# Mixture-of-experts tiles moved from a stage of their own into the filling part and the first half of an attention stage, the gates into its second half

## The chip, the cores and the metric

The kernel runs on one core of one Trainium2 chip. The metric is the device time of one execution in microseconds (us); lower is better. Times were taken over three runs before the change.

## What is computed

The input x has 8 sequences of 1024 tokens of width 256. One layer norm feeds two branches. The attention branch has 16 heads of width 16, rotary embeddings, a bias by relative position and a causal softmax. The other branch is a mixture of 8 experts, two of which serve each token. The output adds their product to x.

```python
xn = _layernorm(x, axis=-1)
s = _L0_attn_ref(xn, Wq, Wk, Wv, Wo, rel_emb)     # softmax(q k^T / 4 + bias, causal) v, then @ Wo
g = _silu(_L0_ffn_ref(xn, router_weight, gate_up_proj, down_proj))
x = x + s * g

# in the expert branch
top_v, top_i = jax.lax.top_k(probs, 2)            # of 8 experts, weights scaled to sum 1
gate, up = jnp.split(h @ gu.T, 2, axis=-1)        # per expert, width 256 each
out = jax.nn.silu(gate) * up @ dp.T
acc + w[:, None] * out
```

## The kernel before

The kernel runs four stages, each in a block of its own with a barrier between.

The token stage (`phase_a`) normalizes 8 blocks of 1024 tokens, writes them transposed to DRAM (`xT_dram`), routes each token, and scatters its row twice into expert queues (`xs`) by indirect DMAs from GpSimd (L238). It fills a table `tab` of 136 tiles of 128 rows, each with its row in the queues and its expert. SP meanwhile loads the weights of all 8 experts into SBUF (`for_later`, L200 and L201) and writes rows of the position bias to DRAM.

The expert stage (`phase_b`) runs over the 136 tiles, software pipelined. For each tile SP reads the table and loads x (L524). TensorE transposes it (L581), multiplies by gate and up of the tile's expert (L589), transposes the product h (L599) and multiplies by the down matrix (L607). ScalarE copies the transposed x (L637), takes a tanh for the silu (L644) and copies the transposed h (L651); VectorE multiplies twice (L673, L678) and copies y (L686); GpSimd stores y (L562). SP also loads the tables that the attention stage needs.

The attention stage (`phase_c`) runs over 32 units, each 4 heads of one sequence. A unit's work is spread over four units of time: projections of unit u+3 (`PROJ`, L1039), transposes and the split into bfloat16 parts of unit u+2 (`QKT`; GpSimd L1350 and L1355, ScalarE L1262), the row maxima of unit u+1 (`MAXI`, TensorE L1057, VectorE L1183 and L1188), and the scores of unit u itself. Those are 39 pieces: a matmul into one of three PSUM banks (L1076), a bias added by VectorE (L1213), an exponential by ScalarE (L1274); a piece can't start before the exponential three pieces ahead of it. Twelve weighted sums (`pv`, L1087) stand between them. All other products of TensorE go through a ring of three PSUM banks, and before a bank is taken again its reader must be done (`take`).

What stands where is written out by `plan(u)`: a list of 50 own steps (`OWN`, pieces and weighted sums), with the other items put in ahead of a given step (`MAX_AT`, `QKT_AT`, `PROJ_AT`, `P1_AT`, `GATE_AT`). TensorE, VectorE and ScalarE all walk through this list, each taking its part in order. Three shorter lists (u = -3 to -1) fill the pipeline. The units run as 4 units written out, a loop of 6 turns with 4 units each, and 4 units written out.

GpSimd has an order of its own in each unit: it gathers the two expert rows of 256 tokens with four indirect DMAs (`gather`, L1370), multiplies the context by the softmax sums (`norm`, L1397), does the two steps of `split`, weights and adds the expert rows (`gate`, L1379, L1385), waits for ScalarE's tanh (L1281, at step 30), finishes the gate (L1388, L1390), and rotates queries and keys (`rope`, L1336 to L1343, two halves). SP stores the context (L980), loads the stacks of bfloat16 parts (L969), the maxima (L975) and x (L959), and stores the gate (L1001), in that order and each behind a wait.

The output stage (`phase_d`) multiplies the context by Wo and the gate and adds x.

Of the kernel before, what the change touches and what calls it, by code (L numbers as in the profile page):

```python
# [19 lines left out]
F32 = mybir.dt.float32  # L20
# [45 lines left out]
def phase_a(nc, x, cst, ffn, att, xs, xT_dram, slots_dram, dl_dram, fvec_dram, frow_dram, tab, unused):  # L66

    with ExitStack() as ctx:
# [83 lines left out]
        dummy_done = sem("dummy_done")  # L152

# [15 lines left out]
        def _(sp):  # L169
# [21 lines left out]
            load(1, 1)  # L191
            sp.wait_ge(f_ready, 1)
# [5 lines left out]
            def for_later(blk):  # L198

                sp.dma_start(ffn["wgu"][:, bass.ds(blk, 1)], cst["wgu"][:, bass.ds(blk, 1)]).then_inc(ffn["loaded"], 16)  # L200
                sp.dma_start(ffn["wd"][:, bass.ds(blk, 1)], cst["wd"][:, bass.ds(blk, 1)]).then_inc(ffn["loaded"], 16)  # L201
                share = 2 * H // B
                sp.dma_start(frow_dram[bass.ds(blk * share, share)],
                             fvec_dram[bass.ds(blk * share, share), :].unsqueeze(1).to_broadcast([share, P, NREL])
                             ).then_inc(f_stored, 16)

            sp.wait_ge(f_stored, 16)
            with sp.Fori(0, B // 2 - 1) as i:
                for j in range(2):
                    blk = i * 2 + j  # L210
                    store(blk, j)
                    sp.wait_ge(xn_ready, blk * T + T)
                    load(blk + 2, j)
                    for_later(blk)
            for j in range(2):
                store(B - 2 + j, j)
                for_later(B - 2 + j)
            for j in range(2):
                sp.wait_ge(xT_stored[j], 16 * (B // 2))
                sp.wait_ge(slot_stored[j], 32 * (B // 2))  # L220
            sp.wait_ge(f_stored, 16 + 16 * B)
# [3 lines left out]
        def _(pool):  # L225
            nc.gpsimd.memset(zero[:], 0.0).then_inc(zero_ready, 1)
            nc.gpsimd.iota(pcol[:], [[0, 1]], channel_multiplier=1,
# [18 lines left out]
            pool.wait_ge(zero_ready, 1)  # L246
            pool.wait_ge(pad_ready, 1)
# [219 lines left out]
def phase_b(nc, cst, ffn, att, frow_dram, xT_dram, xs, ys, tab):  # L467

    U = 4
    with ExitStack() as ctx:  # L470
        def sb(name, shape, dt=F32):
            return ctx.enter_context(nc.sbuf_tensor("b_" + name, shape, dt))

        def sem(name):
            return ctx.enter_context(nc.semaphore("b_" + name))

        ps = ctx.enter_context(nc.psum_tensor("b_ps", [P, 8, 512], F32))
        xt_ps, gu_ps, ht_ps, y_ps = (ps[:, 2 * n:2 * n + 2] for n in range(4))
        wgu, wd, ident = ffn["wgu"], ffn["wd"], att["ident"]
        xt = sb("xt", [P, U, D])  # L480
        xT = sb("xT", [P, 2, KD, P])
        th = sb("th", [P, 2, F])
        ga = sb("ga", [P, 2, F])
        h = sb("h", [P, 2, F])
        hT = sb("hT", [P, 2, KD, P])
        y = sb("y", [P, 2, D])

        x_loaded = [sem(f"x_loaded{n}") for n in range(U)]
        xT_psum = sem("xT_psum")
        xT_ready = sem("xT_ready")  # L490
        gu_psum = sem("gu_psum")
        th_ready = sem("th_ready")
        ga_ready = sem("ga_ready")
        h_ready = sem("h_ready")
        hT_psum = sem("hT_psum")
        hT_ready = sem("hT_ready")
        y_psum = sem("y_psum")
        y_ready = sem("y_ready")
        y_stored = [sem(f"y_stored{n}") for n in range(2)]
        far_zero = sem("far_zero")  # L500

        def fixed(t):
            return isinstance(t, int)

        def loop(eng, body):

            for j in range(U):
                body(0, j)
            with eng.Fori(1, NX // U - 1) as i:
                for j in range(U):  # L510
                    body(i, j)
            for j in range(U):
                body(NX // U - 1, j)

        block = ctx.enter_context(nc.Block())

        @block.sync
        def _(sp):
            def body(i, j):
                t = i * U + j  # L520
                if not fixed(t) or t >= U:
                    sp.wait_ge(xT_psum, t - U + 1)
                row = nc.sync.value_load(tab[0:1, 0, bass.ds(t, 1)], min_val=0, max_val=NROW - P)
                sp.dma_start(xt[:, j, :], xs[bass.ds(row, P), :]).then_inc(x_loaded[j], 16)  # L524

            skewed = (frow_dram.rearrange("n p r -> n (p r)")[:, P - 1:P - 1 + P * (NREL - 1)]
                      .rearrange("n (p r) -> n p r", p=P))
            assert NX // U - 2 >= H  # L530

            def tables(h):

                sp.dma_start(att["bias"][:, bass.ds(h, 1), :].rearrange("p o r -> p (o r)"),
                             skewed[bass.ds(2 * h, 1), :, 0:WB].rearrange("o p r -> (o p) r")
                             ).then_inc(att["loaded"], 16)
                sp.dma_start(att["biasT"][:, bass.ds(h + 1, 1), :].rearrange("p o r -> p (o r)"),
                             skewed[bass.ds(2 * h + 1, 1), :, 0:2 * P].rearrange("o p r -> (o p) r")
                             ).then_inc(att["loaded"], 16)

            for j in range(U):
                body(0, j)

            for dst, name in ((att["wqkv"], "wqkv"), (att["cos"], "cos"), (att["sin"], "sin")):
                sp.dma_start(dst[:], cst[name]).then_inc(att["loaded"], 16)
            sp.dma_start(att["xT"][:], xT_dram[0]).then_inc(att["loaded"], 16)
            with sp.Fori(1, H + 1) as i:
                for j in range(U):
                    body(i, j)
                tables(i - 1)  # L550
            with sp.Fori(H + 1, NX // U - 1) as i:
                for j in range(U):
                    body(i, j)
            for j in range(U):
                body(NX // U - 1, j)

        @block.gpsimd
        def _(pool):
            def body(i, j):
                t = i * U + j  # L560
                pool.wait_ge(y_ready, t + 1)
                pool.dma_start(ys[bass.ds(t * P, P), :], y[:, j % 2, :]).then_inc(y_stored[j % 2], 16)  # L562

            nc.gpsimd.memset(att["biasT"][:, 0, :], 0.0).then_inc(far_zero, 1)
            loop(pool, body)
            pool.wait_ge(far_zero, 1)
            for n in range(2):
                pool.wait_ge(y_stored[n], 16 * (NX // 2))

        @block.tensor  # L570
        def _(pe):
            M = nc.tensor
            pe.wait_ge(ffn["loaded"], 16 * 2 * E)

            def transpose_x(i, jj):
# [1104 lines left out]
```

## Time and profile before

| what | value |
|---|---|
| median of three runs | 2111.69 us (2111.18 to 2116.74) |
| the profiled execution, its own time | 2113.51 us |
| its span | 2111.7 us |
| TensorE busy | 1761.2 us, 83% |
| VectorE busy | 1513.8 us, 72% |
| ScalarE busy | 1056.6 us, 50% |
| GpSimd busy | 952.2 us, 45% |
| DMA, mean | 104 GB/s |

The span runs from the first to the last instruction of the profiled execution. Busy time of an engine is the union of its instructions; matmuls are pipelined, so a busy TensorE is not TensorE at its peak. Each stage has its own limit, so the shares over the whole span say little; the windows by stage and the instructions in order of time within one attention unit say more.

### The profile page before, as it was taken

The numbers are of one execution on the slowest core, as the hardware profiler recorded it, in microseconds if no ns is written. First come the engines' busy times: TensorE is split into PE (matmuls) and PEld (weight loads), VectorE is DVE, ScalarE is ACT, GpSimd is POOL, SyncE is SP. The second block draws the span as 40 slices with busy tenths as digits, with TensorE's granted clock in tenths as the row PEclk, the third lists the DMA queues.
The fourth block names the chain that finished last, engine by engine and source line by source line (L and its number), as shares of the span: only waits on it lengthen the run. The fifth ranks groups of instructions, "written<-read, shape, count | busy, mean of one in ns | idle before, by whom it ended". The sixth has DMA issues, their size and how long they took to land. (4 is left out here: it accounts for less than half of the span.)

```text
span 2111.7 us, 41982 instructions
## 1 busy us (share of the span) xinstructions
PE 1761.2 (83%) x10133; PEld 941.6 (45%) x10134; DVE 1513.8 (72%) x4710; ACT 1056.6 (50%) x2307; POOL 952.2 (45%) x1018
## 2 busy tenths in 40 slices
PE   4352699999996898998898899899889889988767
PEld 3351366666664343444444344444344444442255
DVE  5565233333436899898899889889899888989445
ACT  1010233333332366766676666576667667666522
POOL 2776211111115356556456556546545655553200
PEclk8555799999997799999999999999999999999889
DMA  5775333322223443443363353344345344433099
GB/s 180 253 275 195 130 112 105 107 91 86 88 82 53 55 83 69 72 83 65 62 100 55 69 96 57 68 88 70 62 82 81 52 89 73 64 64 59 26 321 326
DMA packets 178699, 219.04 MB, mean 104 GB/s; under 512 B 60567, under 2 KB 136602, under 8 KB 176460
## 3 DMA queue, kind: packets, MB, share of 16 engines
q1 hardware_dynamic: 159308, 164.84, 36.1%
q0 software_dynamic: 19200, 51.93, 7.0%
q8 instruction: 85, 1.39, 0.3%
q14 instruction: 106, 0.87, 0.2%
HBM read 95.70 MB, written 76.69 MB: 82 GB/s over the span
## 5 line engine op out<-in xcount | busy, mean ns | idle before, releaser
L1274 ACT ACTIVATE c_prob<-c_ps 128x512 f32<-128x512 f32 (+2 forms) x1248 | 646.2, 568 | 250.9 <-DVE c_ps L1213 226.3
L1076 PE MATMUL c_ps<-c_qst,c_kst 99*128 99x512 bf16 (+3 forms) x1536 | 437.7, 337 | 38.2 <-ACT c_prob L1274 25.1
L1213 DVE TENSOR_TENSOR c_ps<-c_ps,att_bias 128x240 f32<-128x240 f32 (+2 forms) x896 | 379.7, 437 | 109.9 <-PE c_ps L1076 100.9
L1057 PE MATMUL c_ps<-c_kst,c_qst 96*128 96x512 bf16 (+3 forms) x1536 | 419.6, 341 | 35.8 <-issue 18.8
L1183 DVE CUSTOM_DVE_ANT_1 c_ps<-c_ps,att_biasT 128x512 f32<-128x512 f32 x600 | 408.0, 707 | 17.0 <-PE c_ps L1057 14.3
L1087 PE MATMUL c_ps<-c_prob,c_vst 128*32 128x512 f32 (+3 forms) x3072 | 330.0, 502 | 44.4 <-ACT c_prob L1274 42.6
L1076 PEld LDWEIGHTS c_ps<-c_qst,c_kst 99*128 99x128 bf16 x1536 | 135.4, 98 | 393.9 <-ACT c_prob L1274 197.6
L589 PE MATMUL b_ps<-ffn_wgu,b_xT 128*128 x544 | 258.4, 598 | 0.8 <-ACT b_xT L637 0.4
L673 DVE SCALAR_TENSOR_TENSOR b_ga<-b_th,b_ps 128x256 f32<-128x256 f32 x136 | 57.2, 421 | 275.5 <-ACT b_th L644 275.5
L562 POOL DMA_DIRECT2D tiles_y<-b_y x136 | 73.5, 540 | 349.4 <-DVE b_y L686 349.0
L1057 PEld LDWEIGHTS c_ps<-c_kst,c_qst 96*128 96x128 bf16 x1536 | 140.0, 99 | 173.1 <-DVE c_mp L1183 51.8
L1188 DVE TENSOR_REDUCE c_mp<-c_ps 128x1 f32<-128x384 f32 (+3 forms) x352 | 216.8, 632 | 0.0
L1039 PE MATMUL c_ps<-att_wqkv,att_xT 128*128 128x192 f32 x1024 | 192.0, 333 | 5.5 <-PEq L470 5.4
L1039 PEld LDWEIGHTS c_ps<-att_wqkv,att_xT 128*128 128x128 f32 x1024 | 178.7, 195 | 18.8 <-issue 5.8
L1183 DVE CUSTOM_DVE_ANT_0 c_ps<-c_ps,att_biasT 128x256 f32<-128x256 f32 (+2 forms) x424 | 163.3, 428 | 23.0 <-PE c_ps L1057 21.2
L1350 POOL TENSOR_TENSOR c_rest<-c_rest,c_part 128x512 f32<-128x512 f32 x64 | 73.9, 1155 | 219.8 <-ACT c_rest L1257 219.8
L238 POOL DMA_INDIRECT queue_x<-a_xn,a_slot x128 | 124.8, 975 | 83.9 <-issue 38.5
L1370 POOL DMA_INDIRECT c_y<-tiles_y,c_row_now x128 | 123.4, 964 | 58.8 <-issue 32.8
L644 ACT ACTIVATE b_th<-b_ps 128x256 f32<-128x256 f32 x136 | 52.1, 383 | 189.0 <-PE b_ps L589 189.0
L1183 DVE DVE_READ_ACCUMULATOR2_ANT c_mp<- 128x1 f32 x1024 | 142.2, 139 | 0.0
L607 PE MATMUL b_ps<-ffn_wd,b_hT 128*128 x544 | 139.9, 380 | 0.5 <-ACT b_hT L651 0.5
L1087 PEld LDWEIGHTS c_ps<-c_prob,c_vst 128*32 128x32 f32 x3072 | 60.8, 108 | 150.9 <-ACT c_prob L1274 87.0
(142 smaller groups left out, 2223.5 us busy)
## 6 DMA issues: line engine op xcount, KB each, us to landing
c_qst<-c_part SPq DMA_DIRECT2D x192, 128.0 KB, 4.6
c_kst<-c_part SPq DMA_DIRECT2D x192, 128.0 KB, 5.8
b_xt<-queue_x SPq DMA_DIRECT2D x136, 128.0 KB, 2.1
tiles_y<-b_y POOLq DMA_DIRECT2D x136, 128.0 KB, 2.2
a_xb<-in_x SPq DMA_DIRECT2D x8, 1024.0 KB, 6.3
xT<-a_xT SPq DMA_DIRECT2D x8, 1024.0 KB, 12.0
att_xT<-xT SPq DMA_DIRECT2D x8, 1024.0 KB, 5.8
gate<-c_z SPq DMA_DIRECT2D x32, 256.0 KB
```

The costliest lines, as they stand in the source:

```text
L238: nc.gpsimd.indirect_dma_start(xs[:, :], bass.IndirectOffsetOnAxis(ap=slot[:, j, c * T + t:c * T + t + 1], axis=0), xn[:, j, t, :], None). ...
L589: ins = M.matmul(gu_ps[:, j % 2, :], xT[:, j % 2, k, :], wgu[:, bass.ds(e, 1), k, :].rearrange("p o n -> p (o n)"), start=(k == 0), stop=( ...
L607: ins = M.matmul(y_ps[:, j % 2, 0:D], hT[:, j % 2, k, :], wd[:, bass.ds(e, 1), k, :].rearrange("p o n -> p (o n)"), start=(k == 0), stop=( ...
L1039: ins = M.matmul(bank[:, t * 256:t * 256 + 3 * G * HD], xT[:, k, (2 * p + t) * P:(2 * p + t + 1) * P], wqkv[:, k, j % NG, :], start=(k == ...
L1057: ins = M.matmul(bank[:, c:c + keys], qst[0:KROWS, j % NG, h, qt * P:(qt + 1) * P], kst[0:KROWS, j % NG, h, k0:k0 + keys], start=True, sto ...
L1076: ins = M.matmul(st_ps[q % NS][:, at:at + e - c], kst[0:KROWS + MROWS, j, h, kt * P:(kt + 1) * P], qst[0:KROWS + MROWS, j, h, kt * P + c:k ...
L1087: ins = M.matmul(o_ps[32 * h:32 * h + 32, c0:c1], vst[:, g, kt, h, :], prob[:, (kt * G + h) % PS, c0 - kt * P:c1 - kt * P], start=(kt == 0 ...
L1183: ins = V.tensor_tensor_reduce(out=scores, in0=scores, in1=table, scale=1.0, scalar=LOWEST, op0=ALU.add, op1=ALU.max, accum_out=out[:, h, ...
L1188: ins = V.tensor_reduce(out[:, :, 1], bank, AX.X, ALU.max)
L1213: V.tensor_tensor(near, near, bias[:, j * G + h:j * G + h + per, 0:w], ALU.add).then_inc(biased, 1)
L1274: nc.scalar.activation(prob[:, at:at + per, c:e], st_ps[q % NS][:, 0:per * (e - c)].rearrange("p (h k) -> p h k", h=per), ACT.Exp).then_in ...
L1370: nc.gpsimd.indirect_dma_start(y[:, c, t, :], None, ys[:, :], bass.IndirectOffsetOnAxis(ap=row_now[:, c, t:t + 1], axis=0)).then_inc(y_loa ...
```

## The change

The expert stage goes. Its tiles are worked in pairs within the attention stage: one pair each in the filling parts -3 and -2, two in -1, and four in each of the units 0 to 15 (`FFN_BASE`, `FFN_AT`), 68 pairs in all. The three products and two transposes of a pair take banks of the ring. Weights are no longer kept for all experts; SP reads the table and loads those of each tile into two buffers. SP now walks through the same plan as the other engines.

The gathers and gates, one in each of 32 units before, run two in each of the units 16 to 31, with ScalarE's tanh at steps 30 and 43. GpSimd's order there is gather, norm, split, gate, gather, half the rotation, gate, the other half. The buffers of gate and pair are shared (`shared`). The tables of the rotation are stored once and broadcast over the four heads. The context is multiplied in place, and the transposed sums use the buffer `rest`. The tables of the attention stage, and the projection weights, are loaded in the token stage, and VectorE waits for the bias tables of each group of heads on a semaphore of its own.

```diff
 # token stage
-                sp.dma_start(ffn["wgu"][:, bass.ds(blk, 1)], cst["wgu"][:, bass.ds(blk, 1)]).then_inc(ffn["loaded"], 16)
-                sp.dma_start(ffn["wd"][:, bass.ds(blk, 1)], cst["wd"][:, bass.ds(blk, 1)]).then_inc(ffn["loaded"], 16)
...
+            for h in range(H):
+                sp.dma_start(att["biasT"][:, h + 1, :], skewed[2 * h + 1, :, 0:2 * P]).then_inc(att["tables"][h // G], 16)
+                sp.dma_start(att["bias"][:, h, :], skewed[2 * h, :, 0:WB]).then_inc(att["tables"][h // G], 16)
...
-def phase_b(nc, cst, ffn, att, frow_dram, xT_dram, xs, ys, tab):
...
 # the plan of the attention stage
-        GATE_AT = 30
+        STACK_AT = (17, 21, 26)
+        CTX_AT = 9
+        GATE_AT = (30, 43)
...
+        FIRST = {-3: (0,), -2: (1,), -1: (2, 3)}
+        FFN_BASE = (0, 10, 20, 30)
+        FFN_AT = (("load", 0), ("x", 3), ("load_d", 3), ("gu0", 6), ("gu1", 8), ("h", 11), ("y", 13), ("store", 15))
+        FFN_RING = ("x", "gu0", "gu1", "h", "y")
...
+            if u == -3:
+                return (ffn(0, "load") + ring(PROJ) + ffn(0, "x", "load_d", "gu0", "gu1", "h", "y", "store"))
+            if u == -2:
+                return (ffn(0, "load") + ring(QKT) + [("stack", 0)] + ffn(0, "x", "load_d")
+                        + [("p1", 0), ("p1", 1), ("stack", 1)] + ffn(0, "gu0", "gu1") + [("stack", 2)]
+                        + ring(PROJ) + ffn(0, "h", "y", "store"))
+            return (ffn(0, "load", "x", "load_d", "gu0", "gu1", "h", "y", "store") + ffn(1, "load")
+                    + ring(QKT) + [("stack", 0)] + ffn(1, "x", "load_d")
+                    + [("p1", 0), ("p1", 1), ("stack", 1)] + ffn(1, "gu0", "gu1") + [("stack", 2)]
+                    + ffn(1, "h", "y", "store") + ring(MAXI[:12]) + ring(PROJ) + ring(MAXI[12:])
+                    + [("ring", ("mT",)), ("m",)])
...
+            if u < NF:
+                for k, base in enumerate(FFN_BASE):
+                    todo += [(base + at, ffn_step(k, name)) for name, at in FFN_AT]
+                todo.append((30, ("ring", ("skip",))))
+            else:
+                todo += [(GATE_AT[0], ("gate", 0)), (GATE_AT[1], ("gate_store", 0)), (GATE_AT[1], ("gate", 1))]
...
 # SP
+            def ffn_load(m):
...
+                if later(m, 1):
+                    sp.wait_ge(fT_ready, m * 2 - 1)
+                for a in range(2):
+                    sp.dma_start(fx[:, a, :], xs[bass.ds(rows[a], P), :]).then_inc(fx_loaded, 16)
+                for a in range(2):
+                    if later(m, 1):
+                        sp.wait_ge(fh_ready, m * 2 - 1 + a)
+                    sp.dma_start(wgu[:, a], cst["wgu"][:, bass.ds(which[a], 1)].rearrange("p o k n -> p (o k) n")
+                                 ).then_inc(wgu_loaded[a], 16)
...
 # TensorE
+                elif name == "y":
+                    pe.wait_ge(fT_ready, m * 2 + 2)
+                    for a in range(2):
+                        pe.wait_ge(wd_loaded[a], m * 16 + 16)
+                        for k in range(KD):
+                            ins = M.matmul(bank[:, a * D:(a + 1) * D], fT[:, a, k, :], wd[:, a, k, :],
+                                           start=(k == 0), stop=(k == KD - 1))
                 else:
...
+                    pe.wait_ge(fT_ready, m * 2 + 1)
+                    pe.wait_ge(wgu_loaded[a], m * 16 + 16)
+                    for k in range(KD):
+                        ins = M.matmul(bank, fT[:, a, k, :], wgu[:, a, k, :], start=(k == 0), stop=(k == KD - 1))
...
 # VectorE
+            def swiglu(m, a, bank):
+
+                v.wait_ge(fth_ready, m * 2 + a + 1)
+                V.scalar_tensor_tensor(out=fth[:, a, :], in0=fth[:, a, :], scalar=1.0, in1=bank[:, 0:F],
+                                       op0=ALU.add, op1=ALU.mult).then_inc(fga_ready, 1)
+                v.wait_ge(fga_ready, m * 2 + a + 1)
+                V.tensor_tensor(fh[:, a, :], bank[:, F:2 * F], fth[:, a, :], ALU.mult).then_inc(fh_ready, 1)
...
 # GpSimd
             def body(u):
-                gather(u)
                 if later(u, 1):
-                    norm(u - 1, u == 1 if isinstance(u, int) else False)
+                    norm(u - 1)
+                split(u + 2)
+                rope(u + 3)
+
+            def body_gate(u):
+                g = u * 2 - 2 * NF
+                gather(g)
+                norm(u - 1)
                 if not (isinstance(u, int) and u + 2 >= NU):
                     split(u + 2)
-                gate(u, 0)
-                gate(u, 1)
+                gate(g, 0)
+                gate(g, 1)
+                gather(g + 1)
                 if not (isinstance(u, int) and u + 3 >= NU):
-                    rope(u + 3)
+                    rope(u + 3, (0,))
+                gate(g + 1, 0)
+                gate(g + 1, 1)
+                if not (isinstance(u, int) and u + 3 >= NU):
+                    rope(u + 3, (1,))
```

## Rows read from the trace of the kernel before

**Rows 1.** By stretch: length, busy us of PE, PEld, DVE, ACT, POOL; clock; DMA.

```profile
1445.64:1485.04 39.40, 35.65 (x241) 16.76 (x241) 35.94 (x114) 27.18 (x57) 23.23 (x25) 1.00 0.42 69
...
651.50:719.60 68.10, 47.76 (x172) 29.34 (x173) 55.63 (x130) 13.10 (x37) 38.58 (x40) 0.65 0.42 56
719.60:1366.00 646.40, 577.44 (x3840) 271.14 (x3844) 572.87 (x1790) 434.32 (x894) 368.62 (x366) 0.98 0.42 72
1366.00:2006.00 640.00, 565.63 (x3706) 254.53 (x3705) 551.50 (x1725) 424.03 (x861) 336.62 (x332) 0.96 0.39 68
```

**Rows 2.** TensorE's gate-up group from 240 to 420: count, then busy us, mean ns.

```profile
L589 PE MATMUL b_ps<-ffn_wgu,b_xT 128*128 x237 | 112.0, 594 | 0.5 <-ACT b_xT L637 0.4
```

**Rows 3.** TensorE in order of time: start us, us, instruction, idle before and its releaser.

```profile
1364.98 1.03 PE L1057 MATMUL c_ps<-c_kst,c_qst 96*128 96x128 bf16 x6 [3.43 <-issue]
...
1450.54 0.88 PE L1076 MATMUL c_ps<-c_qst,c_kst 99*128 99x512 bf16 x2 [0.43 <-ACT c_prob L1274]
...
1483.56 0.64 PE L1087 MATMUL c_ps<-c_prob,c_vst 128*32 128x256 f32 x8 [0.72 <-ACT c_prob L1274]
```

**Rows 4.** Groups over the whole span: count, busy us, mean ns, then idle before.

```profile
L673 DVE SCALAR_TENSOR_TENSOR b_ga<-b_th,b_ps 128x256 f32<-128x256 f32 x136 | 57.2, 421 | 275.5 <-ACT b_th L644 275.5
L644 ACT ACTIVATE b_th<-b_ps 128x256 f32<-128x256 f32 x136 | 52.1, 383 | 189.0 <-PE b_ps L589 189.0
L637 ACT COPY b_xT<-b_ps 128x256 f32<-128x256 f32 x136 | 50.6, 372 | 140.6 <-PE b_ps L581 140.6
...
L1336 POOL TENSOR_TENSOR c_ra<-c_qkf,att_cos 128x512 f32<-128x512 f32 x64 | 81.3, 1271 | 90.4 <-ACT c_qkf L1248 89.9
L1397 POOL TENSOR_TENSOR c_cn<-c_oc,c_rs 128x512 f32<-128x512 f32 x32 | 34.1, 1065 | 46.5 <-ACT c_oc L1290 46.1
```

**Rows 5.** GpSimd in order of time within one attention unit.

```profile
1445.64 0.18 POOL L1362 CAST c_row_now<-c_yrow 128x4 uint32 x1
...
1450.58 0.95 POOL L1370 DMA_INDIRECT c_y<-tiles_y,c_row_now  x1 [0.30 <-issue]
...
1463.96 2.28 POOL L1355 TENSOR_TENSOR c_part<-c_rest,c_part 128x512 bf16<-128x512 f32 x2 [2.92 <-ACT c_part L1262]
1466.20 1.89 POOL L1379 TENSOR_TENSOR c_y<-c_y,c_w_now 128x1024 f32<-128x1024 f32 x1
1468.26 1.28 POOL L1385 TENSOR_TENSOR c_z<-c_y 128x512 f32<-128x512 f32 x1 [0.16 <-POOL c_y L1379]
...
1473.15 1.28 POOL L1390 TENSOR_TENSOR c_z<-c_z,c_y 128x512 f32<-128x512 f32 x1
...
1477.11 1.28 POOL L1343 TENSOR_TENSOR c_qkf<-c_ra,c_rb 128x512 f32<-128x512 f32 x1
```

**Rows 6.** ScalarE in order of time, same unit: the tanh, two exponentials near step 43.

```profile
1471.11 0.62 ACT L1281 ACTIVATE c_y<-c_z 128x512 f32<-128x512 f32 x1
...
1479.34 0.87 ACT L1274 ACTIVATE c_prob<-c_ps 128x384 f32<-128x384 f32 x2 [0.47 <-DVE c_ps L1213]
```

**Rows 7.** SP's DMA issues in order of time: start us, us, line, transfer, count.

```profile
225.39 3.70 SPq L524 DMA_DIRECT2D b_xt<-queue_x  x4
...
1444.71 2.60 SPq L975 DMA_DIRECT2D c_qst<-c_mpart  x3
```

**Rows 8.** DMA issues by line: count, KB each, median us from issue to landing.

```profile
b_xt<-queue_x SPq DMA_DIRECT2D x136, 128.0 KB, 2.1
...
att_xT<-xT SPq DMA_DIRECT2D x8, 1024.0 KB, 5.8
```

**Rows 9.** The filling part in order of time: VectorE's last table, TensorE's first pieces.

```profile
682.37 0.30 DVE L1161 COPY c_yw<-c_w 128x64 f32<-128x64 f32 x2
...
719.59 1.01 PE L1076 MATMUL c_ps<-c_qst,c_kst 99*128 99x512 bf16 x2 [0.99 <-DMA c_qst<-c_mpart]
```

**Rows 10.** The end of the token stage in order of time: SP and GpSimd.

```profile
189.19 0.69 SPq L203 DMA_DIRECT2D bias_rows<-bias_by_distance  x1
...
219.66 0.98 POOL L249 DMA_INDIRECT queue_x<-a_zero,a_padi  x1 [0.30 <-issue]
```

More of the change, by code:

```diff
@@ L891, in plan @@
             out = []
             for n in range(len(OWN) + 1):
-                here = [("ring", it) for at, it in todo if at == n]
-                if n == 0 and (not fixed or u >= 1):
-                    ring_here = len(here)
+                here = [st for at, st in todo if at == n]
+                if n == 0 and u >= 1:
+                    ring_here = sum(st[0] == "ring" for st in here)
                     for at, step in reversed([*zip(END_AT, ("last", "back", "norm"))]):
@@ L898, in plan @@
                 out += here
-                if n == P1_AT and any(it in QKT for _, it in todo):
-                    out += [("p1", 0), ("p1", 1)]
-                if n == GATE_AT:
-                    out.append(("gate",))
-                out += [("step", *st) for st in OWN[n:n + 1]]
-            return [st[1:] if st[0] == "step" else st for st in out]
-        plans = {u: plan(u) for u in [*range(START, 1), 1, NU - 3, NU - 2, NU - 1]}
-        def plan_of(u):
-            return plans[u if isinstance(u, int) and u in plans else 1]
@@ L926, in bank_no @@
-        def bank_no(u, r):
-            return ring_no(u if isinstance(u, int) else 1, r) % NR
+                out += OWN[n:n + 1]
+            if u < NU - 1:
+                out.append(("m",))
+            if u >= NF:
+                out.append(("gate_store", 1))
+            return out
+        plans = {u: plan(u) for u in range(START, NU)}
+        ring_seq = [(u, st[1]) for u in range(START, NU) for st in plans[u] if st[0] == "ring"]
+        first_no = {u: next((n for n, (w, _) in enumerate(ring_seq) if w == u), len(ring_seq))
+                    for u in range(START, NU)}
@@ new lines, in ring_len, with filled, full_no, bank_no @@
+        def ring_len(rep):
+            return sum(st[0] == "ring" for st in plans[rep])
+        def filled(n):
+            return sum(it[0] != "skip" for _, it in ring_seq[:n])
+        def full_no(u, rep, r):
+            n = filled(first_no[rep] + r)
+            if isinstance(u, int):
+                return n
+            per = filled(first_no[rep] + ring_len(rep)) - filled(first_no[rep])
+            return u * per + (n - rep * per)
+        def bank_no(rep, r):
+            return (first_no[rep] + r) % NR
@@ L1162, in _ @@
                               w[:].rearrange("p b (j t) -> p b j t", t=TU)).then_inc(yrow_ready, 1)
-            v.wait_ge(att["loaded"], 16 * NW)
             def maxi(u, j, it, bank):
+                if it == MAXI[0] and not later(u, NG):
+                    v.wait_ge(att["tables"][u], 16 * 2 * G)
                 kind, qt, h0, per, k0, keys = it
```

619 lines of the change are left out of this document (272 added, 347 removed).

## Prediction, made before the changed kernel was run

> **What bounds the kernel now.** I read the windows by stage first, then one attention unit engine by engine, then the rows of the expert stage, then the queues at the seams. The kernel is four stages in a row. The token stage ends near 225 us, where the first load of the expert stage stands [rows 7]; the expert stage lasts to 651.5; the attention stage has a filling part of 68.1 us and two halves of 16 units, 646.4 and 640.0 us [rows 1]; the output stage takes the rest. In the expert stage TensorE is the bound: 237 records of the gate-up line in 180 us, four to a tile, make 59.25 tiles, or 3.04 us a tile [rows 2]. In an attention unit of 39.40 us VectorE is busy 35.94 and TensorE 35.65, ScalarE 27.18 and GpSimd 23.23 [rows 1]. VectorE and TensorE are thus both nearly full, and that is what the reader is to see: an attention unit offers an expert step at most 39.40 - 35.65 = 3.75 us of idle TensorE, where the expert stage needed 3.04 us for each of 136 tiles. A part of that idle time is not free either: at the end of a unit the weighted sums wait for ScalarE's exponentials (0.72 us in one row, and more such waits follow it), and once in four units the loop turns, 3.43 us in which TensorE has nothing to issue [rows 3]. 646.4 over 16 is 40.4 us a unit with the turn, against 39.40 without: 1.0 us a unit.
>
> I make the sum against the profiled execution: its span is 2111.7 us, its own time 2113.5, the median of the runs 2111.69; they agree within 2 us, so the span is taken for the median.
>
> **Term 1, the expert stage goes.** The first load of the expert stage is issued at 225.39 [rows 7], the attention stage begins at 651.5 [rows 1]: 426.1 us removed, with its barrier, GpSimd's stores of y and the table reads of TensorE.
>
> **Term 2, 64 of 68 pairs in the first 16 units.** A pair is two tiles with the same transposes and matmuls as before, so 2 x 3.04 = 6.1 us of TensorE, and four pairs a unit are 24.3. Added to the busy 35.65 that is 60.0 us. From below: busy time counts the tails of matmuls before each wait, and about 2.5 us of those would be filled, so 57.5 us. From above: the waits that remain. I add 1.5 us: the idle 3.75 us of today shrink, since VectorE is no longer late, but the waits at the unit's end stay, and one is new. The loads of a unit's first pair stand on SP behind the three loads of the maxima, which begin at 1444.71 and take 2.60 us [rows 7]. Then come four table reads and two issues, by the 3.70 us for four loads with a read each about 0.9 us a load and so some 3 us, and a landing of 2.1 us [rows 7, 8]: about 1452.4. The fourth piece of that unit, before which x now stands, starts at 1450.54 [rows 3], so TensorE, which works in order, waits 1 to 2 us for x, and with it the pieces behind it. The other pairs are asked for ten steps ahead and cost nothing as long as a weight load lands within some 7 us; 1 MB lands in 5.8 [rows 8]. So a unit is 61.5, with the turn 62.5, and 16 are 1000 us instead of 646.4: **+354**. On the other engines the pair hides: VectorE gets per pair four operations of 0.42 and a copy of at most 0.84 us, so at most 10.1 a unit, ScalarE two tanh of 0.38 and two copies of twice 0.37, 9.0 a unit [rows 4]; 46 and 36 us, both under 61.5. If TensorE were not the cover, VectorE's 46 us would be the floor of the unit. The bounds of a unit are 57.5 (nothing waits) and 68 (below).
>
> **Term 3, the last 16 units carry two gates each.** GpSimd works in order, and here its order decides. Today, counted from the first copy of a unit at 1445.64: the gather ends at 5.9, the second split starts at 18.3, the weighted rows start at 20.6, z is ready at 23.9, ScalarE's tanh ends at 26.1, the gate is done at 28.8 [rows 5, 6]. In the changed order a second gather follows (5.9 us by the same rows: 34.7), then half a rotation (1473.15 + 1.28 to 1477.11 + 1.28, so 4.0: 38.7), then weighting and adding (3.3: 42.0) [rows 5]. ScalarE meets the second tanh at step 43, between the third and the fourth exponential of width 384, which by the last of these rows is at 1479.8, or 34.2 after the start [rows 6]. So ScalarE waits 7.8 us there. Behind it on ScalarE stand the exponentials of the last five pieces; TensorE's next weighted sum needs the first of them, and VectorE's additions need TensorE: three engines stand. While they stand, VectorE finishes the two maxima that it has in its banks, so about 0.8 us come back. I take +7.0 for 13 units and +5 for the last three, which have no rotation between: **+106**. From below it is +0.6 (the tanh alone) if the chain came in time, from above +8.5. The second half rotation ends some 4.0 us after the second gate, about 2 us into the next unit, where nothing needs it for ten steps more.
>
> The rotation now multiplies by a broadcast table in runs of four, which no row shows. Nearest are the plain 128x512 product, 1.271 us, and the broadcast one with runs of 16, 1.065 [rows 4]; I keep 1.27, because the runs here are shorter, and bound the half rotation at 0.4 us less and, if short runs cost as much as the broadcast saves, 0.4 more: 5 us either way over 13 units, and nothing in the first half, where GpSimd waits anyway. The Trainium skill (GPSIMD Engine Reference, section 3.1) says that both operands of a two-input operation share one read port, which makes some 2.6 cycles an element whatever they are; by that the rotation stays at 1.27 and the sum as it is, by the row of the broadcast product it would be 5 us less.
>
> **Term 4, the filling part.** Four pairs run in a row with what fills the pipeline, one step behind the other on TensorE. Before, the first piece comes at 719.59, 68.1 us after the start, and VectorE's tables are done at 682.7 [rows 9]; the first pair's product of gate and up must wait for them, and the second projection, the rotation and the splits now stand behind it in TensorE's order. I cost a pair by its chain: two loads to land (about 3 to 6), TensorE 6.1, two copies of 0.74, tanh 0.38, four operations of 0.42, the copy of y and the hops between, 14 to 17 us; four are 56 to 68, of which some 10 lie beside splits and rotations: **+52**. The bounds are 24 (TensorE's time alone) and 70. The clock is low in this stage, 0.65 of full speed on average [rows 1], as TensorE stands most of it. The Trainium skill (TensorE: Matmul & The Clock Gate, Part 1) says the throttled level is the default and activity releases it, which speaks against putting dense matmuls between waits; by it the four pairs would take up to 49 us of TensorE instead of 24, by the row 24.3 / 0.65 = 37, and 13 us of that are within the upper bound.
>
> **What counts nothing.** SP's 32 table loads at the end of the token stage come after its last issue there at 189.19; even at 0.9 us each they end near 218, before GpSimd's last scatter at 219.66 [rows 10]. If the bias rows were late, the attention stage would start up to 5 us later. The context multiplied in place and the transposed sums in the rest buffer add waits on things finished half a unit before. The output stage is not touched.
>
> **Sum.** 2111.7 - 426.1 + 354 + 106 + 52 = 2197.6; I forecast **2197 us**, 4% slower. The idea fails in this reckoning because the expert tiles move from a stage where TensorE was full to one where it has under 4 us a unit to give, and what it gives is spent on the filling part and on GpSimd's chain.
>
> **Rivals.** (a) Overlap as drawn: TensorE's waits vanish (58.5 with the turn, 936 us, +290), the filling costs only TensorE's time (+24), and ScalarE finds the second z ready (+0.6 x 16 = 10). 2111.7 - 426.1 + 290 + 24 + 10 = 2010. For it: VectorE, the bound of a unit, has room in the first half. Against it: GpSimd would have to be 7.8 us faster over operations whose rows hardly vary. (b) Only the second gate is hidden, the rest as forecast: 2197 - 96 = 2101, at the edge of no change. (c) The other way, worse: the weights. A unit loads eight times 768 KB and moves 2 MB of x and y beside the present load, DMA share 0.42 [rows 1]. If landing times double from 5.8 us [rows 8], gate-up waits 1.5 us in each of four pairs: units of 68.5, 2197 + 96 = 2293. It decides from the point where 1 MB takes longer than about 7 us, since the buffers of a pair come free only about eight steps before they are used again.
>
> **How the numbers follow.** The forecast's mechanism (both TensorE full and the second tanh late) gets 0.67, with its own range 2130 to 2255 from the bounds of terms 2 to 4; (a) 0.11, (b) 0.12, (c) 0.10. About what a measurement of this kernel can tell from no change is 0.3%, 2105 to 2118. Faster: (a), 0.05 of (b) = 0.16; the same: 0.05 of (b) = 0.05; slower: the rest, 0.79. The range leaves out (a) and the upper part of (c): 2075 to 2275.
>
> **What would show it.** In the changed kernel: units of the first half at 61 to 63 us with TensorE busy over 0.95, VectorE near 0.75; in the second half about 47 us, with ScalarE's second tanh released by GpSimd's z after 6 to 8 us and TensorE's weighted sum waiting behind it; the first piece near 345 us. The prediction is wrong if the second tanh finds its z ready, if a unit of the first half comes under 59 us, or if the weights hold up gate-up.

## The result, and the profile after

The changed kernel takes 2445.55 us (median of four runs, 2433.23 to 2449.39) against 2111.43 before: a ratio of 1.157, 95% interval 1.152 to 1.161. The forecast was 2197 us in a range up to 2275: slower was right, the size was not. The profiled execution has a span of 2447.4 us.

The windows by stage of the changed kernel come first (columns as in [rows 1]): the part ahead of the first unit, the output stage, the first 16 units, the last 16, one unit of the last 16 and one of the first 16.

```profile
225.00:360.00 135.00, 82.57 (x240) 43.62 (x238) 54.53 (x150) 18.61 (x46) 28.95 (x31) 0.65 0.33 83
...
2340.00:2447.00 107.00, 76.42 (x391) 61.48 (x389) 54.46 (x129) 24.44 (x65) 1.06 (x1) 0.91 0.96 319
...
356.45:1553.00 1196.55, 1029.81 (x5372) 521.82 (x5373) 724.01 (x2126) 551.15 (x1132) 202.94 (x207) 0.96 0.50 142
1553.00:2340.00 787.00, 610.44 (x3708) 272.29 (x3706) 556.54 (x1726) 432.24 (x879) 487.56 (x497) 0.84 0.37 71
...
1603.30:1653.20 49.90, 39.77 (x242) 18.55 (x241) 36.46 (x115) 27.72 (x58) 32.34 (x33) 0.84 0.44 91
800.70:875.76 75.06, 64.67 (x339) 32.99 (x337) 45.18 (x136) 34.60 (x71) 12.78 (x13) 0.95 0.49 138
```

Against the forecast: the first 16 units take 1196.6 us instead of 1000, the last 16 take 787 instead of 746 (640 of [rows 1] and 106), the part ahead of them ends some 15 us late, the output stage is where it was. 197 + 41 + 15 is 253 of the 250 us between the forecast and the span. So four fifths of the miss lie in the first half. There TensorE is busy 64.67 of 75.06 us, VectorE 45.18: no engine is full, and 10.4 us of TensorE's idle time are to be explained.

The waits of TensorE from 432 to 1500, some 14 units, say on what it stands (us in total, times, longest):

```profile
PE c_ps L933 <- DMA c_shared<-queue_x: 35.8, 13, 3.5
PE c_ps L962 <- DVE c_shared L1157: 18.6, 28, 0.7
PE c_ps L939 <- DVE c_mp L1111: 16.4, 29, 0.9
PE c_ps L1010 <- ACT c_prob L1224: 16.2, 26, 0.7
PE c_ps L970 <- DVE c_shared L1157: 12.9, 15, 0.9
...
PE c_ps L953 <- DMA c_wgu<-in_wgu: 3.1, 4, 1.4
```

The longest is the first pair's rows (line 933 transposes them). Next come many short ones that end on VectorE: line 1157 is the second operation of the expert activation, line 1111 the maxima. TensorE's steps take turns in the three banks of the ring, so a step waits until the step three places before it has been read. VectorE, in turn, stands for ScalarE's tanh (line 1251) ahead of the first operation of each activation, eight times and 15.2 us in the unit from 800.70 to 875.76:

```profile
DVE c_shared L1154 <- ACT c_shared L1251: 15.2, 8, 3.0
```

The weights come near the end of the list. In order of time, TensorE in one unit:

```profile
807.42 1.12 PE L933 MATMUL c_ps<-att_ident,c_shared 128*128 128x128 f32 x4 [3.24 <-DMA c_shared<-queue_x]
...
810.04 3.28 PE L953 MATMUL c_ps<-c_wgu,c_fT 128*128 128x512 f32 x4
...
813.81 1.88 PE L953 MATMUL c_ps<-c_wgu,c_fT 128*128 128x512 f32 x4
...
817.41 0.66 PE L970 MATMUL c_ps<-att_ident,c_qkf 128*128 128x128 f32 x4 [0.90 <-DVE c_shared L1157]
...
1638.71 0.38 PE L980 MATMUL c_ps<-c_kst,c_qst 96*128 96x512 bf16 x1
1646.65 1.51 PE L1010 MATMUL c_ps<-c_prob,c_vst 128*32 128x384 f32 x8 [7.57 <-ACT c_prob L1224]
```

After the wait of 3.24 us the first product of gate and up takes 3.28 us, the second, of the same shape, 1.88. The granted clock tells why: 0.50 from 807.4 to 810.0 and 0.55 from there to 813.2, nearly all at the lower of TensorE's two levels (1.2 of 2.4 GHz), and 1.00 from 813.2 on. The last two rows are of a unit of the second half, where the same happens behind a stall of 7.57 us: 0.50 from 1646.6 to 1653.0. What causes that stall is on ScalarE, and on GpSimd ahead of it (the rows that answer to [rows 5, 6]):

```profile
1645.59 0.63 ACT L1231 ACTIVATE c_shared<-c_shared 128x512 f32<-128x512 f32 x1 [7.65 <-POOL c_shared L1358]
```

```profile
1637.70 0.95 POOL L1344 DMA_INDIRECT c_shared<-tiles_y,c_row_now  x1 [0.30 <-issue]
1638.66 1.10 POOL L1306 TENSOR_TENSOR c_ra<-c_qkf,att_cos 128x512 f32<-128x512 f32 x1
...
1642.24 1.89 POOL L1353 TENSOR_TENSOR c_shared<-c_shared,c_w_now 128x1024 f32<-128x1024 f32 x1
1644.30 1.26 POOL L1358 TENSOR_TENSOR c_shared<-c_shared 128x512 f32<-128x512 f32 x1 [0.17 <-POOL c_shared L1353]
```

The tanh waits 7.65 us for the second z, which GpSimd makes after the second gather and half a rotation.

### The profile page after: what moved, and what is told of

It is laid out like the page before. It is cut to its first block and busy times, and to the rows that moved or that the text cites. A ratio compares the mean times of both kernels' runs of the same rounds, so it can differ in the third digit from the quotient of the medians.

```text
span 2447.4 us, 40355 instructions
## 1 busy us (share of the span) xinstructions
PE 1884.9 (77%) x10133; PEld 978.2 (40%) x10133; DVE 1509.0 (62%) x4642; ACT 1050.4 (43%) x2171; POOL 857.8 (35%) x882
## 5 line engine op out<-in xcount | busy, mean ns | idle before, releaser
L1010 PE MATMUL c_ps<-c_prob,c_vst 128*32 128x512 f32 (+3 forms) x3072 | 350.4, 531 | 163.0 <-ACT c_prob L1224 158.3
L999 PE MATMUL c_ps<-c_qst,c_kst 99*128 99x512 bf16 (+3 forms) x1536 | 454.7, 349 | 19.0 <-ACT c_prob L1224 11.4
L980 PE MATMUL c_ps<-c_kst,c_qst 96*128 96x512 bf16 (+3 forms) x1536 | 436.6, 351 | 35.1 <-issue 14.4
L953 PE MATMUL c_ps<-c_wgu,c_fT 128*128 128x512 f32 x544 | 289.6, 659 | 18.4 <-DMA c_wgu<-in_wgu 9.2
L1306 POOL TENSOR_TENSOR c_ra<-c_qkf,att_cos 128x512 f32<-128x512 f32 x64 | 70.1, 1096 | 507.5 <-ACT c_qkf L1197 506.8
L1154 DVE SCALAR_TENSOR_TENSOR c_shared<-c_shared,c_ps 128x256 f32<-128x256 f32 x136 | 57.3, 421 | 290.9 <-ACT c_shared L1251 290.9
L953 PEld LDWEIGHTS c_ps<-c_wgu,c_fT 128*128 128x128 f32 x544 | 106.8, 209 | 134.7 <-issue 108.3
L1248 ACT COPY c_fT<-c_ps 128x512 f32<-128x512 f32 x136 | 80.5, 592 | 167.0 <-PE c_ps L933 136.6
L946 PE MATMUL c_ps<-c_wd,c_fT 128*128 128x256 f32 x544 | 139.2, 400 | 7.8 <-issue 5.8
L1344 POOL DMA_INDIRECT c_shared<-tiles_y,c_row_now x128 | 123.5, 965 | 59.8 <-issue 33.4
```

What stands on the lines that cost most here:

```text
L946: ins = M.matmul(bank[:, a * D:(a + 1) * D], fT[:, a, k, :], wd[:, a, k, :], start=(k == 0), stop=(k == KD - 1))
L953: ins = M.matmul(bank, fT[:, a, k, :], wgu[:, a, k, :], start=(k == 0), stop=(k == KD - 1))
L980: ins = M.matmul(bank[:, c:c + keys], qst[0:KROWS, j % NG, h, qt * P:(qt + 1) * P], kst[0:KROWS, j % NG, h, k0:k0 + keys], start=True, sto ...
L999: ins = M.matmul(st_ps[q % NS][:, at:at + e - c], kst[0:KROWS + MROWS, j, h, kt * P:(kt + 1) * P], qst[0:KROWS + MROWS, j, h, kt * P + c:k ...
L1010: ins = M.matmul(o_ps[32 * h:32 * h + 32, c0:c1], vst[:, g, kt, h, :], prob[kt % 2][:, h, c0 - kt * P:c1 - kt * P], start=(kt == 0), stop= ...
L1344: nc.gpsimd.indirect_dma_start(y[:, c, t, :], None, ys[:, :], bass.IndirectOffsetOnAxis(ap=row_now[:, c, t:t + 1], axis=0)).then_inc(y_loa ...
```

## The experiments

**The theory.** The first half is late by (i) the wait for the first pair's rows and the clock behind it, (ii) banks of the ring that VectorE holds, on top of TensorE's own work; the second half by GpSimd's order. **Rivals:** the weights loaded per tile hold up the first half; VectorE's chain and not TensorE's work sets the unit; the stall of the second half only moves. Times are medians; the period of a unit is taken from SP's first load of the maxima in each unit, as in these rows of the changed kernel after units 0, 3 and 14 (74.9 us a unit from the first to the last):

```profile
430.02 1.83 SPq L824 DMA_DIRECT2D c_qst<-c_mpart  x3
...
649.26 1.20 SPq L824 DMA_DIRECT2D c_qst<-c_mpart  x2
...
1478.30 1.23 SPq L824 DMA_DIRECT2D c_qst<-c_mpart  x2
```

**1. The first pair's rows loaded early.**

```diff
-                    todo += [(base + at, ffn_step(k, name)) for name, at in FFN_AT]
+                    todo += [(base + at, ffn_step(k, name)) for name, at in FFN_AT
+                             if not (name == "load" and k == 0 and u >= 1)]
+                if u + 1 < NF:
+                    todo.append((42, ("ffn", MU, "load")))
-        LOOPS = ((1, NF // NG), (NF // NG, B - 1))
+        LOOPS = ((1, NF // NG - 1), (NF // NG - 1, NF // NG), (NF // NG, B - 1))
```

> The load of the first pair's rows of the next unit is issued at step 42 of the unit before, in units 1 to 15, instead of at step 0 of its own unit; nothing else moves. Theory (the first half is late because TensorE stands 2.4 to 3.2 us per unit for that load and then works at the lower clock for the next steps): both go, 6 to 7 us per unit, 15 units: about 2345 us (-100). If only the wait itself counts and the clock comes back by itself: 15 x 2.8 = -42, about 2403. Rival (weights or VectorE hold the unit and the load's wait is only where the slack shows): the wait moves to the next step, 2440 to 2450.

2382.32 us, -63. One unit of it by the windows, then the same load after units 0 and 14:

```profile
845.99:916.09 70.10, 62.22 (x338) 31.71 (x338) 44.97 (x134) 34.37 (x71) 12.76 (x14) 1.00 0.54 148
```

```profile
426.45 1.20 SPq L827 DMA_DIRECT2D c_qst<-c_mpart  x2
...
1416.04 1.83 SPq L827 DMA_DIRECT2D c_qst<-c_mpart  x3
```

The wait is gone from the list and the clock is 1.00. The period falls from 74.9 to 70.7, by 4.2 us, of which the wait itself was 35.8 / 14 = 2.6. The clock behind it is the nearest account of the other 1.6, as the first product alone took 1.40 us longer at the lower level; no run parts the two. The theory had put 6 to 7 on both; 4.2 is what they were worth. The unit also shows TensorE's own work at the full clock: 62.2 us, with 7.9 us idle beside it.

**2. The weights almost not loaded.**

```diff
-                    sp.dma_start(wgu[:, a], cst["wgu"][:, bass.ds(which[a], 1)].rearrange("p o k n -> p (o k) n")
+                    cols = slice(0, 2 * F if isinstance(m, int) else 8)
+                    sp.dma_start(wgu[:, a, :, cols], cst["wgu"][:, bass.ds(which[a], 1), :, cols].rearrange("p o k n -> p (o k) n")
```

and the same for the second weight.

> In units 4 to 15 only 8 columns of each weight row are loaded, so most of the weights are left out of the load (the matrix products run at full size over what the tile holds). Rival (the weights, loaded per tile, hold up the first half by their traffic or their landing): the 12 units lose 10 us or more each, about 2325 us or below. Theory (the weights are hidden; only 3.1 us of TensorE's waits in 15 units end on them): no more than 1 us per unit, 2433 to 2449 us.

2438.87 us (two runs, 2427.98 and 2449.77, one on either side of the changed kernel's four): no difference in time is shown. In the trace, that of the faster run, the DMA share of units 4 to 14 falls from 0.50 to 0.28, no wait of TensorE there ends on the weights any more, and the period is 74.1 us against 75.4. So the weights cost at most some 1.3 us a unit, a little over the theory's bound, not the 10 of the rival.

**3. VectorE's activation almost left out.**

```diff
+                w = F if isinstance(m, int) else 8
-                V.scalar_tensor_tensor(out=fth[:, a, :], in0=fth[:, a, :], scalar=1.0, in1=bank[:, 0:F],
+                V.scalar_tensor_tensor(out=fth[:, a, 0:w], in0=fth[:, a, 0:w], scalar=1.0, in1=bank[:, 0:w],
-                V.tensor_tensor(fh[:, a, :], bank[:, F:2 * F], fth[:, a, :], ALU.mult).then_inc(fh_ready, 1)
+                V.tensor_tensor(fh[:, a, 0:w], bank[:, F:F + w], fth[:, a, 0:w], ALU.mult).then_inc(fh_ready, 1)
```

> In units 4 to 15 VectorE's two operations of the expert layer's activation run on 8 of 256 columns, so most of the hidden values are left out; the products of TensorE stay. Theory (ring banks that wait for this pair of operations and for the maxima behind it on VectorE cost about 5 us per unit): TensorE's waits that end on the activation's lines vanish in these units and 3 to 5 us per unit go, 12 units: 2385 to 2410 us. Rival (VectorE has slack here, the x load and TensorE's own work set the unit): under 1 us per unit, 2433 to 2449.

2404.5 us, -41: 3.2 us a unit by the periods (75.4 to 72.1). The waits on this pair of operations go: in units 4 to 14 they fall from 35.1 us in all to 2.4, by 3.0 us a unit, nearly all of what the unit gained. What is left in the list is mostly of the units that were not edited (waits of TensorE, 432 to 1500, this kernel):

```profile
PE c_ps L962 <- DVE c_shared L1158: 6.6, 18, 0.7
...
PE c_ps L970 <- DVE c_shared L1158: 2.5, 3, 0.8
```

So VectorE, 60% busy, does hold TensorE up: as it has time to spare, it does so by when its operations end and not by their sum.

**4. TensorE's expert products halved**, on top of experiment 1:

```diff
-                    for k in range(KD):
-                        ins = M.matmul(bank, fT[:, a, k, :], wgu[:, a, k, :], start=(k == 0), stop=(k == KD - 1))
+                    kd = KD if isinstance(m, int) else KD // 2
+                    for k in range(kd):
+                        ins = M.matmul(bank, fT[:, a, k, :], wgu[:, a, k, :], start=(k == 0), stop=(k == kd - 1))
```

and the same for the second product.

> On top of the early load (2382.3 us): in units 4 to 15 the expert products of TensorE run over half of their contraction, so half of those sums is left out; the transposes, the loads and all work of the other engines stay. That takes 4 pairs of two products of 0.94 us and one of 1.0 us, about 11.5 us, from TensorE's 62.2 us of a 70.1 us unit. Theory (TensorE's own work is what sets these units): nearly all of it comes back, 9 to 11.5 us per unit, 12 units: 2245 to 2275 us. Rival (the chain from product to tanh to VectorE and back to the ring's bank sets them): the waits grow by what the work loses, under 4 us per unit, above 2335.

2310.78 us, -72, between the two. The reason is a slip in the edit's reach: the loop of a single turn, units 12 to 15, kept its full products (8.59 us of gate-up work from 822 to 883, 15.43 from 1207 to 1277), so it holds for the eight units 4 to 11 only. One of them:

```profile
822.22:883.37 61.15, 52.08 (x306) 25.61 (x307) 44.85 (x134) 33.95 (x71) 12.80 (x14) 1.00 0.64 169
```

TensorE's work fell from 62.2 to 52.1 us, the unit from 70.1 to 61.2. Over the eight units the period fell by 8.9 of the 10.1 us taken away: 88% comes back. TensorE's idle time in the unit rose from 7.9 to 9.1 us, so little of the gain is lost to waits. TensorE's own work sets these units, and the waits come on top of it.

**5. The ring's steps spread**, on top of experiment 1:

```diff
-        QKT_AT = (10, 14)
-        PROJ_AT = (18, 26, 39, 44)
+        QKT_AT = (12, 15)
+        PROJ_AT = (17, 25, 37, 44)
```

and one block of maxima from step 11 to 12.

> On top of the early load (2382.3 us): four projections and two transposes of q and k stand one or two steps off, so that fewer ring steps come two places behind an expert product, and one block of maxima moves one step; the work is the same. Theory (the 5.4 us of TensorE's waits per unit that end on VectorE are a matter of order): 1 to 2 us per unit, 16 units: 2350 to 2366 us. Rival (VectorE must wait for each tanh in its own order, wherever the ring steps stand): within 8 us of 2382.

2409.3 us, 27 slower than experiment 1: neither expected it. The period of the first half rose by 1.0 us, that of the second, where these steps move too, by 1.2. In units 4 to 14 the waits on the activation fell from 3.2 to 2.3 us a unit, and a new one on ScalarE's copy, 0.7 us, stands ahead of the products (waits of TensorE, 432 to 1500):

```profile
PE c_ps L983 <- DVE c_shared L1160: 13.1, 30, 0.6
PE c_ps L983 <- DVE c_mp L1114: 12.3, 29, 0.4
...
PE c_ps L956 <- ACT c_vst L1201: 9.8, 15, 0.7
```

The edit was drawn for a wait on the step two places before; the ring has three banks, so it is the step three places before that counts. By that count two projections and a transpose did leave their place behind an activation, but other steps, blocks of maxima and the transposes of the first pair's h, came to stand there. TensorE's busy time also rose, by 0.8 us a unit; why stays open, and so does whether some order has few waits, as only this one was tried.

**6 to 8. The second half: ScalarE's tanh later, GpSimd's rotation later, both.**

```diff
-                todo += [(GATE_AT[0], ("gate", 0)), (GATE_AT[1], ("gate_store", 0)), (GATE_AT[1], ("gate", 1))]
+                todo += [(GATE_AT[0], ("gate", 0)), (GATE_AT[1], ("gate_store", 0)), (49, ("gate", 1))]
```

```diff
                 gather(g + 1)
-                if not (isinstance(u, int) and u + 3 >= NU):
-                    rope(u + 3, (0,))
                 gate(g + 1, 0)
                 gate(g + 1, 1)
                 if not (isinstance(u, int) and u + 3 >= NU):
-                    rope(u + 3, (1,))
+                    rope(u + 3)
```

> Only ScalarE's second tanh of the last 16 units moves, from step 43 to step 49; GpSimd's order stays. The kernel with both moves took 2327.7 us, 118 below the changed kernel. Theory (the stall is ScalarE's place in line: exps of the scores stand behind the tanh; moving it later lets them pass): 5 us per unit, 13 units, about 2380 us (2365 to 2395), and the rest of the 118 needs the other move. Rival (GpSimd's order alone matters; the tanh only reports it): under -20, above 2425.

> Only GpSimd's order in the last 16 units moves: both halves of the rotation come after the second gate; ScalarE's second tanh stays at step 43. Theory: the second z comes earlier by the half rotation of 3.6 us, the wait of 7.65 us becomes 4.0, 13 units: -47, with the clock after a shorter wait up to -65, 2380 to 2400 us. Rival (the half rotation only fills time in which GpSimd waits for a transfer): under -10, above 2435.

> In the last 16 units both halves of the rotation come after the second gate on GpSimd, and ScalarE's second tanh stands at step 49 instead of 43. Theory (the second tanh waits 7.65 us in every unit for the second z, which GpSimd makes only after half a rotation, and TensorE then works at the lower clock for a while): the wait goes, 13 units fall from 49 to 42 us, about 2345 us (-100; -90 to -115). Rival (GpSimd itself is the bound of these units, with its 31 us of busy work and its descriptors): the wait moves to a later reader of GpSimd, under -30, above 2415.

The tanh alone: 2350.93 us, -95. The rotation alone: 2422.7, -23. Both: 2327.68, -118, the sum of the two. With both the period is 42.2 us instead of 50.1, and the tanh waits less than 1 us:

```profile
1675.38 0.63 ACT L1231 ACTIVATE c_shared<-c_shared 128x512 f32<-128x512 f32 x1 [0.91 <-POOL c_shared L1358]
```

The tanh's place was thus most of it, more than either side expected of it (65 at most 80). The rotation gave less than its 3.6 us a unit, 23 / 13 = 1.8, for a reason that its trace shows, GpSimd in the kernel with this edit alone:

```profile
1679.06 0.95 POOL L1344 DMA_INDIRECT c_shared<-tiles_y,c_row_now  x1 [0.30 <-issue]
1681.90 1.89 POOL L1353 TENSOR_TENSOR c_shared<-c_shared,c_w_now 128x1024 f32<-128x1024 f32 x1 [1.90 <-DMA c_shared<-tiles_y,c_row_now]
```

Without the rotation between them, the weighting waits 1.90 us for the gather to land. The half rotation had covered that, so taking it out brings 3.6 - 1.9 = 1.7 us.

**9 and 10. The part ahead of the units.** Each pair's load issued one pair earlier; and, in another kernel, VectorE's constant fill and tables behind the first activation.

```diff
-                return (ffn(0, "load") + ring(QKT) + [("stack", 0)] + ffn(0, "x", "load_d")
-                        + [("p1", 0), ("p1", 1), ("stack", 1)] + ffn(0, "gu0", "gu1") + [("stack", 2)]
+                return (ring(QKT) + [("stack", 0)] + ffn(0, "x", "load_d")
+                        + [("p1", 0), ("p1", 1), ("stack", 1)] + ffn(0, "gu0", "gu1") + [("stack", 2)] + ffn(1, "load")
```

and so for the other two turns of this part.

> In the part ahead of the first unit each pair's load is issued one pair earlier, ahead of the second half of the pair before; nothing in the units moves. Theory (TensorE's waits for rows at 256.9, 282.2 and 304.4, 19.2 us in all, are exposed): -15 to -19, 2427 to 2431 us. Rival (other waits in this part, VectorE's 13.2 us ahead of the activation among them, set its end): under -5, 2440 or more.

```diff
                                 swiglu(mac(u, it[1]), 0 if it[2] == "gu0" else 1, bank)
+                                if isinstance(u, int) and u == START and it[2] == "gu1":
+                                    ahead()
```

where ahead() holds the fill and the tables, which stood ahead of the steps.

> VectorE's constant fill of 13.7 us and its preparation of the tables, 6.3 us, come behind the first pair's activation instead of ahead of it; nothing else moves. Theory (TensorE's 13.2 us of wait at 243.9 us are the place of the first activation in VectorE's line): -10 to -13, 2432 to 2436 us. Rival (the part ahead of the units ends on the chain of the projections, the rotation on GpSimd and the stacks, so that the wait is only moved): under -4, 2441 or more.

The early loads: 2433.52 us, -12, with runs (2424.66 to 2436.34) that just overlap those of the changed kernel; the theory had -15 to -19, the rival under -5. The part takes 110.6 us from its first load to the first load of maxima, where the nine kernels that left it unedited take 124.1 to 134.5. The other one: 2456.48 us, +11. The wait is only moved, as the rival had it (2441 or more), and grows in moving (waits of TensorE, 225 to 365):

```profile
PE c_ps L933 <- DMA c_shared<-queue_x: 37.1, 3, 24.4
```

The fill now delays VectorE's copy of the first pair's y to 261.01; SP, in order, stands at the store of that y until 261.72, and the load of the second pair's rows is behind it, at 264.79. A wait of 13.2 us for the first activation and one of 6.4 for the second pair's rows became one of 24.4.

**11 and 12. What paid, together** (experiments 1, 8 and 9), and the same with the fill behind the copy of the first y and the tables behind that of the second.

> All that paid together: the early load of the first pair's rows (-63 by itself), both moves of the last 16 units (-118 by itself) and the loads of the part ahead of the units one pair earlier (about -15 to -19). The three lie in different stretches, so they should add: 2245 to 2255 us. If one shifts a wait into another's stretch: 2265 to 2300. Either way above the kernel before, by over 130 us: what is left is the extra 12 us per unit of TensorE's own time and the ring's waits.

> The best of these kernels (2244.3 us: early load, both moves of the last 16 units, loads ahead of the units one pair earlier) with VectorE's constant fill of 13.7 us behind the copy of the first pair's result, and its preparation of the tables behind the copy of the second pair's. In the kernel with both ahead of that copy TensorE's wait only moved, from 13.2 us for the first activation to 24.4 us for the second pair's rows, whose load stands behind the store of that copy. Theory (the part ahead of the units is late by VectorE's place for work that nobody waits for): -8 to -13, 2231 to 2236 us. Rival (this part ends on the chain of the projections, rotation and stacks, and any order of VectorE gives the same end): 2241 to 2247.

2244.27 us, some 8 below the sum of the parts (2252), a ratio of 1.061 (1.058 to 1.064): still 131 us above the kernel before, 2113.63 on that chip. The last one: 2238.51 us beside 2108.51 before on its chip, the same ratio of 1.061: no change shown. In the one trace of each, the part ahead of the units takes 106.5 us instead of 110.6. Most of TensorE's wait on the activation went from the first pair to the second, where a projection now stands 10.8 us.

## Why the prediction was wrong

**The bound was right.** The expert tiles left a stage where TensorE was full for units where it has under 4 us to give, and experiment 4 shows it: a microsecond of TensorE's work less is 0.88 us of unit less. Even the best version (experiment 11) loses by this. From load of maxima to load of maxima its first 16 units take 70.8 us each against 40.3 before, 488 more; its part ahead of them is 46 us longer (110.6 against 64.8 from 651.5 on, both up to the first load of maxima); its last 16 units take 1.5 us more each, 24; with the 426 of term 1 and 2 for an earlier start taken off, this is +130, as its span of 2241.2 has it. A pair now costs 30.5 / 4 = 7.6 us, where the stage by itself took 426.1 / 68 = 6.3.

**The step that failed is term 2, "From above: the waits that remain. I add 1.5 us".** A unit was to be 62.5 us with the turn and is 74.9, 16 units 197 us too much. The 12.4 us by the runs: TensorE's work was 62.2 and not 60.0 (+2.2). The first pair's rows were waited for as forecast, but the wait is 2.6 us, and with what the slower clock behind it costs 4.2 (experiment 1). The idle 7.9 us of the unit without that wait were not in the sum, which had today's 3.75 us shrink "since VectorE is no longer late": by the waits of the kernel of experiment 1, some 6 of the 7.9 end on VectorE, 3.2 on the activation (taken away in experiment 3) and 2.5 on the maxima, which no run took away. The rest, 0.6, is the turn of the loop. Together 14.9, minus the 1.5 and 1.0 that the term had. It failed because the term compared VectorE's busy 46 us with a unit of 61.5 and took that for cover. "On the other engines the pair hides" is true of the sum and false of the order: with three banks, TensorE waits until VectorE has read the bank of three steps ago, behind a tanh that VectorE itself waits for (15.2 us a unit). Where the 2.2 us of TensorE's own work come from was not tried.

**Term 3** had the mechanism and its size at the spot: a wait of 7.65 us where 7.8 was forecast. The unit is 50.1 and not 47. A part of that is the term's base: 40.0 is the mean of all 16 units, and the units compared here (17 to 28) took 40.8 before. With the wait taken away (experiment 8) they take 42.2; where these 1.4 us go was not tried. So the wait cost some 7.9 us a unit, where the term had put 7.0. The term left out that TensorE works at the lower clock after the stall (1.51 us for the eight records behind it, mean 0.84 in the unit); that is the nearest account of the difference, and no run parts it from the wait.

**The rotation's price.** The broadcast product took 1.096 us (line 1306, 64 times), not 1.27: the row of [rows 4] with a broadcast operand, 1.065, was the nearer one. From the Trainium skill (GPSIMD Engine Reference, section 3.1), which has some 2.6 cycles an element for a two-input operation, the forecast took that the price stays at 1.27 whatever the operands are. With the 1.2 GHz of that section the figure gives an estimate of 1.11 us for 512 elements, near the broadcast product; the plain product took 1.271 [rows 4], so here the operands do make a difference, and the measurement decides. It moved no more than 5 us.

**Term 4** was some 7 to 18 us short (117 us to the first load of maxima by the forecast, 124.1 to 134.5 measured). TensorE's work on the four pairs took 45.4 us there (lines 933 to 953, 221 to 356), at a mean granted clock of 0.66, where the term's pair had 6.1 and four so 24: the 49 that stood beside it was the nearer figure. The first activation stands behind VectorE's fill and tables, as I wrote, but experiments 10 and 12 did not bring this price back: the wait changed places, and no gain in time was shown. The loads one pair too late (experiment 9) could be taken out.

**The rivals.** (a) and (b) are out: units and tanh both waited. (c), the weights, is out as well: at most 1.3 us a unit against 6 forecast (experiment 2). That its total, 2293, was nearer than mine is luck.

## What to carry to other kernels

Ask of each engine that is to hide work not how full it is but where in its line the new operations stand, and who holds a buffer until they are done: with few buffers a hand-over that comes late is paid by the bound engine. Not all waits of TensorE cost the same: here the rows behind waits of 3.24 and 7.57 us ran at a granted clock of 0.50, while the unit of experiment 1, whose waits are at most 0.9 us, kept 1.00. A load issued earlier and a tanh placed later, edits of a few lines, brought 63 and 95 us. And an operation that seems to delay a chain may be covering a transfer: look at what would be late next before moving it.

## What the runs showed of the hardware

The product with a broadcast operand on GpSimd takes 1.096 us over 128x512 (line 1306), where the plain one took 1.271 in the kernel before [rows 4]. TensorE's four records of 128x512 gate-up products take 1.88 us at a granted clock of 1.00 and 3.28 at some 0.55, right after a wait of 3.24 us. An indirect gather's result is read 1.9 us after GpSimd is done with its last issue, when nothing stands between (experiment 7).
